# Attention: the first maximum tile of a unit issued ahead of its two scores

## What was changed

In each unit the first maximum tile, if the unit has one, is issued ahead of the two scores. The second tile of a unit stays behind the first part of the fill. No other engine's program changes, and the waits stay with their instructions.

```diff
                         tiles = list(max_tiles(g, e)) if has_next(b, g) else []
+                        for t in tiles[:1]:
+                            max_scores(b, g, n + 1, t)
                         score(n, g, e, 0)
                         score(n, g, e, 1)
-                        for t in tiles[:1]:
-                            max_scores(b, g, n + 1, t)
                         for t in turns(b, g, e):
```

## What the kernel has to compute

```python
q = _split(lora_linear(x, Wq, bq, Bq, Aq))
k = _split(lora_linear(x, Wk, bk, Bk, Ak))
v = _split(lora_linear(x, Wv, bv, Bv, Av))
scores = jnp.einsum('bhqd,bhkd->bhqk', q, k) * SCALE
attn = jax.nn.softmax(scores, axis=-1)
out = jnp.einsum('bhqk,bhkd->bhqd', attn, v)
...
return lora_linear(out, Wo, bo, Bo, Ao)
```

## Where the time went without the edit

| | |
|---|---|
| time, median of 3 runs | 3028.01 us (3027.42 to 3028.32) |
| profiled execution, its time | 3027.46 us |
| its span | 3025.7 us |
| TensorE matmuls busy | 2650.9 us, 88% |
| VectorE busy | 1603.7 us, 53% |
| ScalarE busy | 1128.9 us, 37% |
| GpSimd busy | 1007.4 us, 33% |
| mean granted TensorE clock | 0.944 |
| maximum matmuls (L1873) | 1024, 385 ns in the mean |
| score matmuls (L1890) | 1024, 390 ns in the mean |
| reductions of the maxima (L1728) | 512, 1219 ns in the mean |
| exponentials (L1630) | 1024, 684 ns in the mean |

### Its profile

How to read it: one execution, slowest core, us unless ns; L and a number is a source line. 1 busy time by engine, 2 the same in 40 slices (tenths; PEclk the granted TensorE clock), 3 DMA queues, 4 the chain that set the end, 5 groups by cost and what they waited for, 6 DMA issues and landing times. The chain is left out here.

```text
span 3025.7 us, 36337 instructions
## 1 busy us (share of the span) xinstructions
PE 2650.9 (88%) x13043; PEld 1259.8 (42%) x13043; DVE 1603.7 (53%) x2058; ACT 1128.9 (37%) x1825; POOL 1007.4 (33%) x555
## 2 busy tenths in 40 slices
PE   7999930899999946899999999999999876999998
PEld 6888820555555522223233322332333212444443
DVE  4556559544446453566556655566566613344433
ACT  2222211222222211466654665556555661222221
POOL 0000025000000001377766776667865780000000
PEclk9999965899999958899999999999999998999999
DMA  3121122310011022121202221111211202000100
GB/s 125 42 84 55 56 90 66 143 31 28 28 55 69 31 80 70 42 70 43 91 22 70 71 70 44 57 60 51 66 43 50 70 1 113 28 29 28 55 28 28
DMA packets 88289, 172.97 MB, mean 57 GB/s; under 512 B 10945, under 2 KB 11073, under 8 KB 87745
## 3 DMA queue, kind: packets, MB, share of 16 engines
q1 hardware_dynamic: 84576, 166.10, 16.8%
q10 hardware_dynamic: 3552, 4.79, 0.5%
HBM read 107.57 MB, written 63.05 MB: 56 GB/s over the span
## 5 line engine op out<-in xcount | busy, mean ns | idle before, releaser
L1630 ACT ACTIVATE att_probs<-att_score_ps,att_exp_scale 128x512 f32<-128x512 f32 x1024 | 644.6, 684 | 484.5 <-PE att_score_ps L1890 472.7
L1728 DVE TENSOR_REDUCE att_row_max<-att_max_ps 128x1 f32<-128x1024 f32 x512 | 608.3, 1219 | 312.8 <-PE att_max_ps L1873 311.7
L1530 POOL TENSOR_TENSOR att_prob_sums<-att_prob_sums,att_probs 128x1024 f32<-128x1024 f32 x256 | 598.8, 2355 | 52.2 <-ACT att_probs L1630 51.1
L1890 PE MATMUL att_score_ps<-att_queries,att_keys 98*128 98x512 f16 x1024 | 329.7, 390 | 54.4 <-ACT att_probs L1630 41.0
L1873 PE MATMUL att_max_ps<-att_keys,att_queries 96*128 96x512 f16 x1024 | 302.7, 385 | 44.6 <-DMA att_keys<-att_key_rows 22.4
L836 POOL TENSOR_TENSOR ffn_var_eps<-ffn_moments,ffn_eps 128x4 f32<-128x4 f32 x16 | 3.2, 199 | 1007.1 <-DVE ffn_moments L940 1007.1
L1903 PE MATMUL att_mix_ps<-att_probs,att_v 128*32 128x512 f32 x2048 | 273.6, 618 | 2.1 <-DVE att_z L1760 2.0
L1890 PEld LDWEIGHTS att_score_ps<-att_queries,att_keys 98*128 98x128 f16 x1024 | 81.0, 98 | 387.4 <-ACT att_probs L1630 239.7
L1526 POOL TENSOR_TENSOR att_prob_sums<-att_probs 128x1024 f32<-128x1024 f32 x64 | 149.9, 2357 | 261.5 <-ACT att_probs L1630 261.5
L869 ACT ACTIVATE ffn_gated<-ffn_gate_ps,gate_scale 128x512 f32<-128x512 f32 x96 | 66.2, 690 | 380.7 <-PE ffn_up_ps L1024 377.7
L973 DVE TENSOR_TENSOR ffn_hidden<-ffn_up_ps,ffn_gated 128x512 f32<-128x512 f32 x88 | 60.7, 690 | 259.0 <-ACT ffn_gated L869 259.0
(11 more groups left out here) (209 smaller groups left out, 4750.5 us busy)
## 6 DMA issues: line engine op xcount, KB each, us to landing
ffn_x_tok<-after_stage SPq DMA_DIRECT2D x16, 1024.0 KB, 7.3
att_x_tok<-after_stage SPq DMA_DIRECT2D x16, 1024.0 KB, 9.0
att_queries<-att_query_rows SPq DMA_DIRECT2D x32, 384.0 KB, 5.0
att_keys<-att_key_rows SPq DMA_DIRECT2D x32, 384.0 KB, 6.2
ternary_raw<-in_L_ffn_w SPq DMA_DIRECT2D x3, 2816.0 KB, 18.2
ret_x_t<-in_L_attn_x_T SPq DMA_DIRECT2D x8, 1024.0 KB, 7.2
ret_x_tok<-in_L_attn_x SPq DMA_DIRECT2D x8, 1024.0 KB, 5.5
after_stage<-ret_total SPq DMA_DIRECT2D x8, 1024.0 KB, 5.0
```

Source lines behind the costliest of these rows:

```text
L1530: nc.gpsimd.tensor_tensor(sums, sums, probs[:, kt % RING, heads], ALU.add).then_inc(pooled, 1)
L1630: nc.scalar.activation(probs[:, kt % RING, PAIR * pair + i], score_ps[:, i], ACT.Exp, scale=exp_scale[:, 0:1]).then_inc(exp_made, 1)
L1728: nc.vector.tensor_reduce(row_max[:, t:t + 1], max_ps[:, t % 2], AX.XY, ALU.max, negate=True).then_inc(maxed, 1)
L1890: nc.tensor.matmul(score_ps[:, i], keys[:, g % 2, j, kt * P:(kt + 1) * P], queries[:, g % 2, j, half * CHUNK:(half + 1) * CHUNK], start=Tr ...
```

## On the chip

Change in run time: +0.2%.

The changed kernel took 3033.59 us (median of 20 runs, 3027.72 to 3040.92) beside 3028.08 us before (median of 20 runs, 3024.11 to 3032.38). The ratio is 1.002, 95% interval 1.0013 to 1.0027: slower by some 5.5 us. The profiled execution of the changed kernel took 3039.73 us, span 3037.9 us, 6 us above the median, so its trace shows more of the loss than the median has. The mean granted TensorE clock of the 20 runs is 0.941 (0.938 to 0.943); over the 27 runs of the kernel before that were timed beside the last three experiments it is 0.944 (0.941 to 0.947).

What follows compares the result with a forecast made beforehand. TensorE was taken to set the attention's time; only the fill waits counted, 29 x 0.45 = 13 us at most, half of it, 6 us, likely, giving 3022 us, between 3008 and 3035; faster 0.48, same 0.29, slower 0.23.

Steps and rivals of the forecast that it cites:

- the fill waits shrink: Fills behind att_x_tok, att_sums_turned and att_v evictions: bank free up to 0.45 us earlier, 13 us at most, 6 us likely.
- the 39 waits of the maxima stay about as long: The maxima's waits for VectorE keep about their length where their chain moves up too; no size given.
- The clock: A stall such as that before 1507 is followed by granted clock 0.50; a few shortened enough would add some us.
- the later exponentials have room: Exponentials start about 0.45 us later, but ScalarE idled 1.27 us before them and the following mix needs the unit before.
- The strongest way to the other side: The 39 waits for VectorE do not move up, scores stand behind them: 39 x 0.45 = 17 us, so 3045 us.

Runs made afterwards that it cites:

- the last three experiments: Changed kernel, old order in 18 places: 3026.7 us; kernel before, new order there alone: 3033.8 us; changed kernel, old order in unit 27: 3031.96 us.
- Two halves of a reordering: Kernel before with the new order only in odd units between the first unit and unit 27, 3028.66 us; or only in the other units, 3049.72 us.

## Afterwards

### Why the prediction was wrong

The forecast was a gain of 6 us, to 3022 us; the kernel became 0.2% slower, 5.5 us.

- **That the fill waits shrink: right, in size too.** Reductions that start 0.43 us earlier free the shared bank earlier. The waits of the fills (projections, values and outputs) for VectorE's evictions (att_x_tok, att_sums_turned and att_v) fell from 23.4 to 16.4 us, 7.0 us, where 6 us were forecast. What was wrong is that this sum was taken for the whole effect.
- **That the 39 waits of the maxima stay about as long, so that they add nothing to the sum: wrong, and the step that failed.** A maximum tile waits until VectorE has reduced the tile two before it. These waits rose from 20.7 us (39) to 27.7 us (48). Some 6 us of this rise lie in short waits (mostly 0.22 us each before, 0.45 us after), 1 us in the three long ones of unit 20. Where VectorE is late, TensorE used to run the two scores first, inside the wait. With the maximum ahead they stand behind it, and ScalarE stands too (3.35 us in one such unit).
- **The waits for loads were left out of the sum.** At the first unit of a step the maximum also waits for the loads of the keys or for the transposed rows. Those for the loads rose from 8.0 to 12.7 us, and one of 2.1 us, put down to no other engine by the profile, is new. The maximum waits together outweigh the gain.
- **The main cause of the loss is the order at the few long waits.** With the new order only in the first unit of each step and in unit 20 of three steps of the last group, 18 of the 360 units that hold maxima, the kernel took 3033.8 us, ratio 1.002 (1.0011 to 1.0029), as slow as the whole change. With the old order put back in these 18 alone it took 3026.7 us, 0.9993 (0.9984 to 1.0002). How the loss divides between the 15 first units and the three units 20 was not tried.
- **The other 342 units bring no gain clear of noise either.** In the kernel with the old order in these 18 units alone the fill waits are as short as in the changed one, but in the same fourteen of the 16 steps the maximum waits for VectorE are 5.0 us longer than in the kernel before and the score waits 4.3 us longer; TensorE's idle time there is 83.9 us, in the kernel before 82.3. The interval of that kernel, from 0.9984, leaves a gain of at most 5 us: the forecast 6 us would not have come without the long waits either.
- **The clock was named only as a chance of a gain; it went the other way.** Stalls at unit 20 grew from 1.72 and 1.88 us to about 2.15 us, and in the same fourteen steps time at 1.2 GHz rose from 34.1 to 61.4 us in the two traces. TensorE's busy time there rose by 9.6 us for the same matmuls, its idle time by 5.5 us, in a trace that is 6 us slower than the median. With eight unread matmuls put into the three stalls of unit 20 the clock stayed at 2.4 GHz behind two of them and was low for 3.4 instead of 6.8 us behind the third, and the kernel took 3030.55 us instead of 3033.59. So some 3 of the 5.5 us hang on the clock behind these stalls, a size that is not sharp; how the remainder splits between waiting and clock at the other 15 places was not tried.
- **That the later exponentials have room: right in most units.** Over the attention the score waits hardly changed (32.5 to 34.3 us). An unforecast term is unit 28, the first without a maximum: its first score waits 5.0 us in all instead of 1.4. Putting the old order back in unit 27 alone gave 3031.96 us, a part too small to separate.
- **The strongest way to the other side was named rightly and sized too high.** It put the scores behind all 39 waits at 0.45 us each, 17 us (the product is 17.6). But 17 of the 39 lie in the first step's maxima, which are issued alone and which the change does not touch, and the growth in the short ones was about matched by the shorter fill waits; it was the long ones that counted.
- **A gain in one wait need not reach the end.** With only the odd inner units changed, the fill waits shrank by as much, and the kernel took 3028.66 us beside 3028.54 before: in the fourteen steps the waits of the scores for the exponentials had risen from 31.6 to 38.6 us, and TensorE's idle time was that of before (81.7 and 82.3 us).

### What to carry to other kernels

On an engine that works in order, put ahead of a wait what can run without it: an instruction that is moved forward to feed another engine earlier carries its own wait with it, and all behind it stands. Move it where it does not wait, and leave the old order where it does; here that was 18 of 360 units, and they made the loss. When a change moves the order, list every wait of the moved instruction, loads included, before counting the waits that it shortens; a wait that shrinks is a gain only if no other on the same engine grows in its place.

### What the runs showed of the hardware

Stalls of TensorE of 1.3 to 2.3 us, with dense work on either side, were followed by 1.2 GHz, though not each time: before the change two stalls of unit 20 of 1.88 us stood in steps of the same form, and only one of them was followed by the lower clock; after it all three, of 2.14 and 2.15 us, were. With eight unread matmuls put into the three stalls, about 1 us of idle time stood ahead of them, and the clock stayed at 2.4 GHz behind two and fell to 1.2 GHz behind one. The Trainium skill, "TensorE: Matmul & The Clock Gate", Part 1, says that how many matmuls run at the lower clock when a kernel starts differs between runs of the same kernel. No run here counts matmuls at the start. The mean granted clock of a whole run does vary: over the changed kernel's 20 runs, of the same instructions, from 0.938 to 0.943, and the slower runs tend to have the lower one (0.940 in the mean of the slower ten, 0.942 of the faster ten).

Two halves of a reordering did not add up: 0 us for the one, 21 us for the other, 5.5 us together.
